# Two binary depthwise convolutions: band rows written on 28 partitions, and a pair of images as one moving run

## The diff under test

The taps are loaded by a second transfer, broadcast to 28 partitions, at the head of SyncE's ring. The rows, with their zeros, are built in SBUF on 28 partitions, the first 16 by VectorE at once, the other 48 after the signs of image 1 (cleared and signed by GpSimd), and each part is stored by one transfer. The first bands move from ScalarE's ring to SyncE's, where x goes as well, and fewer images stand ahead of each step. In PSUM the two images of a pair have a pitch of 114 columns, and a matmul's moving operand is one run of 226 columns with the two border columns between the images; what falls in between isn't read.

```diff
+IMAGE_PITCH = W + 2
+RUN = PAIR * IMAGE_PITCH - 2
-MEAN1_AT = PAIR * W
+MEAN1_AT = RUN
-BEFORE_ROWS = 2
-BEFORE_BANDS = 4
-BEFORE_OTHERS = 8
+BEFORE_ROWS = 1
+BEFORE_BANDS = 2
+BEFORE_OTHERS = 6
...
-        tap_rows = sb("tap_rows", [BAND_ROWS, BAND_ROW + 1], FP8)
-        zeros = sb("zeros", [COPIES, M], FP8)
+        row_taps = sb("row_taps", [COPIES, BAND_ROWS, TAPS, TAPS], F32)
+        rows = sb("rows", [COPIES, ROW_W], FP8)
+        zeros = sb("zeros", [1, GAP], FP8)
...
-            return slots[0:H, i // PAIR % SLOTS, :, j * W:(j + 1) * W]
+            return slots[0:H, i // PAIR % SLOTS, :, j * IMAGE_PITCH:j * IMAGE_PITCH + W]
...
-        def store_rows(queue, first, end, at, signal):
-            queue.dma_start(
-                band_rows[:, M + at:M + at + (end - first) * BAND_ROW].rearrange("r (c t) -> c r t", c=end - first),
-                tap_rows[first:end, 0:BAND_ROW].bitcast(BYTE).unsqueeze(1).broadcast_to([end - first, COPIES, BAND_ROW])
-            ).then_inc(signal, DMA)
+        def place_taps(first, end, at, signal):
+
+            row = rows[:, M + at:M + at + (end - first) * BAND_ROW].rearrange("r (c d t) -> r c d t", d=TAPS, t=PITCH)
+            for dy in range(TAPS):
+                nc.vector.tensor_scalar(row[:, :, :, TAPS - 1 - dy], row_taps[:, first:end, dy, :],
+                                     -4.0, None, ALU.mult, saturate=False).then_inc(signal, 1)
...
+            sp.dma_start(row_taps[:, :, :, :].rearrange("r c a b -> r (c a b)"),
+                         bass.AP(k.tensor, 0, [[0, COPIES], [1, BAND_ROWS * TAPS * TAPS]])).then_inc(row_taps_loaded, DMA)
             for i in range(BEFORE_ROWS):
                 load_first(i)
-            sp.wait_ge(first_rows_stored, 3 * DMA)
+            sp.wait_ge(first_taps_placed, TAPS)
+            sp.dma_start(band_rows[:, 0:FIRST_ROW_W], rows[:, 0:FIRST_ROW_W].bitcast(BYTE)).then_inc(first_rows_stored, DMA)
             for i in range(BEFORE_ROWS, BEFORE_BANDS):
                 load_first(i)
-            sp.wait_ge(first_bands, H // COPIES * DMA)
+            sp.wait_ge(first_rows_stored, DMA)
+            load_bands(sp, 0, OTHERS_AT - 1, first_bands)
             for i in range(BEFORE_BANDS, BEFORE_OTHERS):
                 load_first(i)
             sp.wait_ge(sum_rows_ready, 3)
             load_sums(sp, FIRST_ROWS, BAND_ROWS, OTHERS_AT, other_sums)
-            store_zeros(sp, ROW_W - M, M, other_rows_stored)
-            store_rows(sp, FIRST_ROWS, BAND_ROWS, OTHERS_AT, other_rows_stored)
+            sp.wait_ge(other_taps_placed, TAPS)
+            sp.dma_start(band_rows[:, FIRST_ROW_W:], rows[:, FIRST_ROW_W:].bitcast(BYTE)).then_inc(other_rows_stored, DMA)
             for i in range(BEFORE_OTHERS, SINGLE):
                 load_first(i)
-            sp.wait_ge(other_rows_stored, 2 * DMA)
+            sp.wait_ge(other_rows_stored, DMA)
             load_bands(sp, OTHERS_AT, BAND_W, other_bands)
...
-            act.wait_ge(taps_placed, TAPS)
-            store_rows(act, 0, FIRST_ROWS, 0, first_rows_stored)
-            sum_image(0)
-            act.wait_ge(first_rows_stored, 3 * DMA)
-            load_bands(act, 0, OTHERS_AT - 1, first_bands)
...
-                                slots[:, p % SLOTS, c, 0:PAIR * W], bands[:, at:at + M],
-                                signs[layer][:, p % RING, c, :, dx:dx + W],
+                                slots[:, p % SLOTS, c, 0:RUN], bands[:, at:at + M],
+                                signs[layer][:, p % RING, c, :, :].rearrange("h j w -> h (j w)")[:, dx:dx + RUN],
```

More of the change, by code:

```diff
@@ L51 @@
 BAND_W = BANDS + GAP
+FIRST_ROW_W = M + OTHERS_AT
 ROW_W = M + BANDS + M
@@ L111, in sign_conv_kernel @@
         zeros_set = sem("zeros_set")
+        first_rows_cleared = sem("first_rows_cleared")
+        other_rows_cleared = sem("other_rows_cleared")
+        row_taps_loaded = sem("row_taps_loaded")
+        first_taps_signed = sem("first_taps_signed")
+        first_taps_placed = sem("first_taps_placed")
+        other_taps_signed = sem("other_taps_signed")
+        other_taps_placed = sem("other_taps_placed")
         taps_signed = sem("taps_signed")
-        taps_placed = sem("taps_placed")
         tap_sums_ready = sem("tap_sums_ready")
@@ L190, in halved @@
             return p >= PAIRS - HALVED
-        def store_rows(queue, first, end, at, signal):
-            queue.dma_start(
-                band_rows[:, M + at:M + at + (end - first) * BAND_ROW].rearrange("r (c t) -> c r t", c=end - first),
-                tap_rows[first:end, 0:BAND_ROW].bitcast(BYTE).unsqueeze(1).broadcast_to([end - first, COPIES, BAND_ROW])
-            ).then_inc(signal, DMA)
-        def store_zeros(queue, at, count, signal):
-            queue.dma_start(band_rows[:, at:at + count], zeros[:, 0:count].bitcast(BYTE)).then_inc(signal, DMA)
+        def place_taps(first, end, at, signal):
[3 more added lines that the diff above has]
+                                     -4.0, None, ALU.mult, saturate=False).then_inc(signal, 1)
         def load_bands(queue, first, end, signal):
@@ L275, in _ @@
             nc.gpsimd.memset(averager[:, :], 1.0 / (H * W * GROUP)).then_inc(constants_set, 1)
+            nc.gpsimd.memset(rows[:, FIRST_ROW_W:].bitcast(U32), 0).then_inc(other_rows_cleared, 1)
+            pool.wait_ge(row_taps_loaded, DMA)
+            other_taps = row_taps[:, FIRST_ROWS:, :, :]
+            nc.gpsimd.tensor_scalar(other_taps, other_taps, 0.0, 0.5, ALU.is_ge, ALU.subtract
+                                    ).then_inc(other_taps_signed, 1)
             def clip0(i):
@@ L338, in _ @@
             act.dma_start(taps[:, :, :], k.rearrange("c l a b -> (c l) a b")).then_inc(taps_loaded, DMA)
-            act.wait_ge(zeros_set, 2)
-            store_zeros(act, 0, M, first_rows_stored)
-            store_zeros(act, M + FIRST_BANDS, GAP, first_rows_stored)
-            act.wait_ge(taps_placed, TAPS)
-            store_rows(act, 0, FIRST_ROWS, 0, first_rows_stored)
-            sum_image(0)
-            act.wait_ge(first_rows_stored, 3 * DMA)
-            load_bands(act, 0, OTHERS_AT - 1, first_bands)
+            act.wait_ge(zeros_set, 1)
             act.wait_ge(sum_rows_ready, 3)
@@ L349, in _ @@
             summed = SLOTS * PAIR
-            for i in range(1, summed):
+            for i in range(summed):
                 sum_image(i)
@@ L369, in _ @@
             nc.vector.memset(idle[:, :].bitcast(U32), 0).then_inc(idle_set, 1)
-            nc.vector.memset(tap_rows[:, :].bitcast(U32), 0).then_inc(zeros_set, 1)
+            nc.vector.memset(rows[:, 0:FIRST_ROW_W].bitcast(U32), 0).then_inc(first_rows_cleared, 1)
             nc.vector.memset(zeros[:, :].bitcast(U32), 0).then_inc(zeros_set, 1)
+            dve.wait_ge(row_taps_loaded, DMA)
+            first_taps = row_taps[:, 0:FIRST_ROWS, :, :]
+            nc.vector.tensor_scalar(first_taps, first_taps, 0.0, 0.5, ALU.is_ge, ALU.subtract
+                                    ).then_inc(first_taps_signed, 1)
+            dve.wait_ge(first_rows_cleared, 1)
+            dve.wait_ge(first_taps_signed, 1)
+            place_taps(0, FIRST_ROWS, 0, first_taps_placed)
             dve.wait_ge(taps_loaded, DMA)
@@ L375, in _ @@
             dve.wait_ge(taps_signed, 1)
[L376 to L380, removed]
             upper, lower, whole = (tap_sums[:, s, :] for s in range(3))
@@ L434, in add @@
                 where = pair(p)[:, :, channels, :]
-                taken = slots[0:H, p % SLOTS, channels, 0:PAIR * W].rearrange("h c (j w) -> h j c w", j=PAIR)
+                taken = slots[0:H, p % SLOTS, channels, 0:PAIR * IMAGE_PITCH
+                              ].rearrange("h c (j w) -> h j c w", j=PAIR)[:, :, :, 0:W]
                 nc.vector.tensor_tensor(where, where, taken, ALU.subtract).then_inc(added, 1)
@@ L439, in _ @@
                 sign0(i)
+                if i == PAIR - 1:
+                    dve.wait_ge(other_rows_cleared, 1)
+                    dve.wait_ge(other_taps_signed, 1)
+                    place_taps(FIRST_ROWS, BAND_ROWS, OTHERS_AT, other_taps_placed)
             for p in range(PAIRS):
```

## What the kernel has to compute

```python
def _gn(v, G=32, eps=1e-5):
    g = v.reshape(B_, H_, W_, G, C_ // G)
    m = jnp.mean(g, axis=(1, 2, 4), keepdims=True)
    s = jnp.var(g, axis=(1, 2, 4), keepdims=True)
    return ((g - m) / jnp.sqrt(s + eps)).reshape(v.shape)

def conv(x, kernel):          # ste_sign: 1 where >= 0, else -1
    xq, kq = ste_sign(x), ste_sign(kernel)
    return jax.lax.conv_general_dilated(xq, kq.reshape(3, 3, 1, C), (1, 1), 'SAME',
        feature_group_count=C, dimension_numbers=('NHWC', 'HWIO', 'NHWC'))

x = x + conv(_gn(x), L0_kernel)
x = x + conv(_gn(x), L1_kernel)
```

## The kernel as it stood

| | |
|---|---|
| time, median of 3 runs | 250.16 us (248.52 to 253.58) |
| the profiled execution, its time and span of its slowest core | 246.9 us; 244.9 us |
| busy share: TensorE, VectorE, ScalarE, GpSimd | 74%, 72%, 62%, 17% |
| moved | 54.79 MB, mean 224 GB/s |
| chain that ended last: TensorE, DMA, issue, ScalarE | 38%, 24%, 14%, 12% |

### One profiled run, no edit

One profiled execution on the slowest core, in us unless ns is written; L12 is line 12 of the kernel. 1 busy time (PEld: TensorE's weight loads), 2 busy tenths in 40 slices (PEclk: granted clock), 3 DMA queues, 4 the chain that ended last, 5 costly groups with the idle time before them and its releaser, 6 DMA issues.

```text
span 244.9 us, 5175 instructions; the slowest of 8 cores (237.4 to 244.9 us)
## 1 busy us (share of the span) xinstructions
PE 181.9 (74%) x1666; PEld 166.7 (68%) x1666; DVE 176.2 (72%) x301; ACT 151.2 (62%) x287; POOL 41.9 (17%) x73
## 2 busy tenths in 40 slices
PE   7123778047007999998999999999989999998951
PEld 6112657046006888888888888888878888888851
DVE  0501277235005699999999999999999999999882
ACT  0313561640065788888888877888888888745410
POOL 8300010010012031112111122211121111222000
PEclk9755879858755899999999999999999999999995
DMA  5165999998999989999999999999995445444444
GB/s 130 27 148 115 252 58 164 213 160 119 230 255 237 286 343 247 291 319 340 274 381 302 360 360 279 315 301 305 318 300 196 134 134 164 149 157 156 155 147 131
DMA packets 10200, 54.79 MB, mean 224 GB/s; under 512 B 3230, under 2 KB 3678, under 8 KB 8606
## 3 DMA queue, kind: packets, MB, share of 16 engines
q1 hardware_dynamic: 9314, 53.68, 80.3%
q10 hardware_dynamic: 860, 0.77, 1.6%
HBM read 28.13 MB, written 26.31 MB: 222 GB/s over the span
## 4 chain that ended last, share of the span: by engine, by line
PE 38%; DMA 24%; issue 14%; ACT 12%; DVE 3%; SPq 2%; POOL 2%; ACTq 2%; POOLq 0%; DVEq 0%
PE slots L499 34%; ACT unread L325 12%; DMA blocks<-x 10%; DMA band_rows<-tap_rows 8%; PE slots L475 4%; DMA bands<-band_rows 3%; POOL pair_sums L294 2%; DMA taps<-k 2%; DVE blocks L436 2%; SPq L225 1%; SPq L205 1%; DVE signs L427 1%; DVE taps L373 1%; ACTq L205 1%; ACTq L324 0%
## 5 line engine op out<-in xcount | busy, mean ns | idle before, releaser
L499 PE MATMUL slots<-signs,bands 113*128 113x224 bf16 x1536 | 163.9, 268 | 10.4 <-DVE signs L427 4.2
L499 PEld LDWEIGHTS slots<-signs,bands 113*128 113x128 fp8e4 x1536 | 150.7, 101 | 17.9 <-issue 11.2
L313 ACT ACTIVATE unread<-blocks 112x896 bf16<-112x896 f32 x64 | 60.2, 946 | 35.8 <-DMA blocks<-x 30.0
L427 DVE SCALAR_TENSOR_TENSOR signs<-slots,means,blocks 112x448 bf16<-112x448 f32 x128 | 78.8, 679 | 3.8 <-DVE means L416 0.8
L325 ACT ACTIVATE unread<-slots 112x896 bf16<-112x896 f32 x64 | 58.0, 912 | 33.5 <-PE slots L499 33.5
L436 DVE TENSOR_TENSOR blocks<-blocks,slots 112x896 f32<-112x896 f32 x64 | 69.5, 1087 | 12.5 <-PE slots L499 9.6
L281 POOL TENSOR_SCALAR signs<-compared 112x896 bf16<-112x896 bf16 x30 | 28.5, 951 | 109.7 <-ACT compared L335 109.7
L475 PEld LDWEIGHTS slots<-pair_sums,averager 112*112 112x112 f32 x64 | 9.0, 182 | 42.9 <-issue 42.8
L475 PE MATMUL slots<-pair_sums,averager 112*112 112x4 f32 (+1 forms) x64 | 10.8, 240 | 36.1 <-POOL pair_sums L294 36.0
L335 ACT ACTIVATE compared<-blocks,minus_means 112x896 bf16<-112x896 f32 x30 | 31.0, 1034 | 4.3 <-DVE minus_means L418 4.3
L416 DVE COPY means<-slots 112x4 f32<-112x4 f32 (+1 forms) x32 | 5.0, 155 | 26.0 <-PE slots L475 26.0
(11 more groups left out here) (19 smaller groups left out, 15.3 us busy)
## 6 DMA issues: line engine op xcount, KB each, us to landing
out<-blocks SPq DMA_DIRECT2D x31, 784.0 KB, 9.2
blocks<-x SPq DMA_DIRECT2D x13, 1568.0 KB, 14.8
blocks<-x SPq DMA_DIRECT2D x12, 392.0 KB, 7.5
bands<-band_rows SPq DMA_DIRECT2D x4, 445.4 KB
out<-blocks SPq DMA_DIRECT2D x2, 392.0 KB, 3.1
bands<-band_rows ACTq DMA_DIRECT2D x4, 148.7 KB
band_rows<-tap_rows SPq DMA_DIRECT2D x1, 444.9 KB
band_rows<-tap_rows ACTq DMA_DIRECT2D x1, 148.3 KB
```

What stands on the lines that cost most here:

```text
L313: nc.scalar.activation(unread[0][:, i % RING, :, :], item(i), ACT.Copy, accum_out=image_sum(i)).then_inc(image_sum_ready, 1)
L427: nc.vector.scalar_tensor_tensor(sign_of(1, i, channels), slot_of(i)[:, channels, :], mean1_of(i), item(i)[:, channels, :], ALU.add, ALU.i ...
L499: last = nc.tensor.matmul(slots[:, p % SLOTS, c, 0:PAIR * W], bands[:, at:at + M], signs[layer][:, p % RING, c, :, dx:dx + W], start=(laye ...
```

## Forecast, written ahead of the run

The prediction took the kernel, where the change acts, to be bound by the order and speed of its first transfers. 250 less 12 for block 3 less 1 for the moving run gave 237 us, range 228 to 247.

## Timing with the edit

Run time went down by 6.1%.

The changed kernel takes 234.52 us (median; 233.45 to 235.53) against 250.38 us before in the same session: a ratio of 0.9389, 95% interval 0.9302 to 0.9476. The forecast was 237 us, with a range of 228 to 247.

The account below looks back on a forecast made before the run.

Parts of the forecast that it names:

- the run ends at a fixed pace after block 3: End of the run: it follows block 3 at a fixed pace, so 10 to 14 us should reach the end.
- Block 3 was forecast at 55 to 60 us: Head transfers: the fourth block of four images comes at 55 to 60 us instead of 69.5.
- 12 from block 3: End of the run: 12 us taken off the 250 us because block 3 comes earlier.
- a rate of 250 to 330 GB/s: One ring (rows, six images, bands, block 3): stepped at the GB/s of undisturbed stretches to date block 3.
- The other rival, the order: Experiments' rival, head ring: order is the main cause; strips hide among images, block 3 by 58 us, 234 to 238 us.
- conv 0 at about 17 us: Head, first pair's convolution of layer 0: starts at about 17 us instead of 22.85.
- The moving run: Loop matmuls, 226 columns for 224: a pair could lose 0.2 us if the image break costs; 1 us average gain.
- The way to the other side: Transfers: 28-partition rows use engines unevenly, bands at 119 GB/s, block 3 near 69 us, matmuls add 1 to 2: 252 us.

## Looking back

### Why the prediction was right

**Main cause.** The gain comes from storing the band rows to HBM as 28 long rows in each of two stores, instead of 448 and 1344 strips of 339 bytes. With only the strips put back into the changed kernel, its order of transfers and its matmuls left as they are, it takes 252.13 us, against 234.52 with long rows and 250.82 for the kernel before. In the middle of such a store the transfer engines are fully taken and move 37 to 51 GB/s, about a fifth of the 214 to 273 that the changed kernel moves between 20 and 32 us. By bytes the second store is 0.456 MB (1344 times 339 bytes), under 2 us at 250 GB/s; as strips it holds up the ring (SyncE's queue of transfers) for 16 to 20 us, as long rows for at most 5.7, or 7.6 in the old order.

**How it reaches the end.** The prediction said that the run ends at a fixed pace after block 3 (the fourth block of four images) has come. It does: over seven kernels (the one before, the changed one and five variants of it) block 3 came between 55.3 and 74.8 us, and the rest took 174.9 to 176.8 us each time. In the kernel before, the fastest core had block 3 at 62.13 us and ended at 237.4, the slowest at 69.64 and 244.9: 175.3 us both. So the changed kernel's 55.28 instead of 69.64 is worth 14.4 us, and the span of the profiled execution fell by 13.1. Block 3 was forecast at 55 to 60 us.

**The size, 13 us forecast and 15.9 measured.** The 13 were 12 from block 3 and 1 from the moving run. The profiled executions took 246.9 and 233.45 us, so between them the sum was about right, but with terms that were not: block 3 came 14.4 us earlier, what follows it took 1.2 us longer (176.5 instead of 175.3), and the moving run gave nothing that could be measured. That they add up to 13 is luck. The other 2.4 us lie in which executions were profiled: that of the kernel before was 3.5 us under its median, that of the changed kernel 1.1.

Luck is also in block 3's arrival. It was worked out with a rate of 250 to 330 GB/s, and block 3 came at the early edge of its range, although from 20 to 46 us the changed kernel moved only 219 GB/s, and around 40 to 44 us 146. What made up for that, the record doesn't show. What nobody forecast is that the cores came together: block 3 came over a spread of 62.1 to 69.6 us before, 68.0 to 74.8 with the strips put back, and 54.0 to 55.3 with long rows, and the time is that of the slowest core.

**The other rival, the order.** One ring with 1, 2 and 6 images ahead of the steps (first rows, first bands, other rows) is worth something only with long rows. With strips the new order took 252.13 us and the old one, in the kernel before, 250.82; with long rows the new one took 234.52 and the old one 239.92, and part of that last difference is a later arrival of the taps. So the order isn't the cause of the gain, though it adds up to 5.4 us to it. The prediction did not price it by itself.

**The step that failed: conv 0 at about 17 us.** Conv 0, the first pair's convolution of layer 0, started at 21.21 us, and over the cores at 19.6 to 21.2, where the kernel before had 22.1 to 23.8. The forecast took the first bands for what it waits for last. But in the kernel before the timeline already names another transfer, the zeros behind the row of sums (the bands' last partition): "[3.86 <-DMA bands<-zeros]". By the landings in the changed kernel's trace the first bands were there by 17.5 us, about where the forecast had them; the zeros came at 21.0. They were issued from ScalarE's ring at 12.59 us, some 2.6 us late, because two VectorE instructions on three elements per partition took 2.85 and 2.78 us instead of 0.16 and 0.15, and were on their way for 8.4 us instead of 6.4. It cost nothing measurable at the end: TensorE stood still for 11.67 us later on, waiting for block 3.

**The moving run.** A matmul now streams the two images of a pair as one run of 226 columns instead of two of 112. An average gain of 1 us was counted, in case the break between the images explained why a matmul takes 10 ns more than 224 columns at 2.4 GHz. The break isn't it. 24 matmuls took 2.51 us with 226 columns and 2.50 with 224, a pair 5.63 and 5.62 us, and with the run alone undone the kernel took 235.93 us, no measurable difference. What the 10 ns are was not tried.

**The way to the other side.** It was that the other channels' bands land as slowly as before, so that block 3 stays near 69 us. The slowness did come: block 3, behind those bands, was on its way for 27.25 us from its issue, against 25.55 before. But the bands were issued 16.6 us earlier, at 25.64 instead of 42.22 us, and that decided.

### What to carry to other kernels

A store of 0.46 MB in 1344 pieces cost this kernel some 15 us. Read the GB/s of a stretch beside its share, not the share alone: here a full share at 40 to 50 GB/s went with small pieces. It was worth building the long row in SBUF, even on 28 partitions and with more vector work, so that each partition leaves as one piece. And find the one transfer that the steady part hangs on, here block 3: the end moved with it in all seven kernels, while the start of the first convolution, between 19.7 and 24.9 us, did not order their times.

### What was not expected of the hardware

Doubling the pieces to 678 bytes left most of the cost: 252.13 us with 339 bytes, 245.6 with 678, 234.52 with whole rows of 5.4 and 16 KB. In the middle of the 678-byte pieces' store the transfer engines moved 103 to 150 GB/s, between the 37 to 51 of the short ones and the 214 to 273 of the changed kernel. The Trainium skill, "DMA: Bandwidth & Descriptors", section Specifications, gives 512 bytes as the least transfer for full rate; here 678 bytes, past that figure, are far from it, and the measurement decides. Whether the number of the pieces, their length or where they start in memory sets the cost was not separated.

Small VectorE instructions were stretched while GpSimd cleared memory. In the changed kernel (timeline):

```profile
4.13 3.23 POOL L282 MEMSET signs<- 17x3648 bf16 x1
4.39 3.32 DVE L206 TENSOR_SCALAR rows<-row_taps 28x48 fp8e4<-28x48 f32 x3
...
8.35 3.51 POOL L288 MEMSET rows<- 28x4100 uint32 x1
...
9.03 2.85 DVE L404 TENSOR_SCALAR sum_rows<-tap_sums 64x3 fp8e4<-64x3 f32 x1
9.11 2.78 DVE L406 TENSOR_SCALAR sum_rows<-tap_sums 64x3 fp8e4<-64x3 f32 x1
```

The last two end, at 11.88 us, when the clearing ends, at 11.86; in the kernel before, with GpSimd idle there, the same two took 0.16 and 0.15 us. With the old order put back into the changed kernel the taps came later, and the overlap changed sides (timeline):

```profile
7.46 4.48 DVE L206 TENSOR_SCALAR rows<-row_taps 28x48 fp8e4<-28x48 f32 x3
...
8.09 3.51 POOL L284 MEMSET rows<- 28x4100 uint32 x1
...
13.26 0.16 DVE L407 TENSOR_SCALAR sum_rows<-tap_sums 64x3 fp8e4<-64x3 f32 x1
13.34 0.15 DVE L409 TENSOR_SCALAR sum_rows<-tap_sums 64x3 fp8e4<-64x3 f32 x1
```

The same two, after the clearing, take 0.16 and 0.15 us again, and the writes of the first rows, now beside it, last until 11.94 us. So the stretching goes with the overlap. It isn't every instruction: one on 339 columns took 0.50 us beside the clearing (at 8.42 us) and 0.50 without it. In the changed kernel the writes of the first rows are themselves beside an earlier clearing and last 3.32 us, and the first store waits for them; what that is worth at the end, no run shows.

The Trainium skill, "GPSIMD Engine Reference", section Specifications, says that GpSimd's way into SBUF is shared with VectorE and contended by VectorE instructions in a 2-port mode or with two SBUF inputs. The overlap fits it; whether these instructions ran in such a mode, no run here shows.
